# Second product of a routed expert layer: both weight parts in one 512-column matmul, with the weighting of the result shared between two engines

## The chip, the cores and the metric

The kernel runs on one core of one Trainium2 chip. The metric is the device time of one execution, in microseconds (us). A core has TensorE (PE in the profile, with its weight loads as PEld), VectorE (DVE), ScalarE (ACT), GpSimd (POOL) and a queue of transfers (SP). They run on their own and wait for each other on semaphores. SBUF is the working memory of 128 partitions; PSUM is the memory that TensorE writes to, here one tensor `bank` of 8 banks of 512 fp32 values a partition.

## The reference, cut to what matters

x is 8 x 256 rows of 256 features. An attention over 120 context rows is added to x; then each row goes through 2 of 8 experts, chosen by a gate:

```python
x = x + tanh(g_xattn) * attention(layernorm(x), ctx, ctx, mask, W_out, scale, log_C)
xn = layernorm(x)
top_w, top_idx = top_k(xn @ W_gate, 2); top_w = softmax(top_w)
for e in range(8):
    h = gelu(xn @ W_in[e] + b_in[e])        # 256 -> 1024
    y = h @ W_out[e] + b_out[e]             # 1024 -> 256
    out = out + combine[..., e, None] * y
return x + tanh(g_ffn) * out
```

## The kernel before, in words

**First half (to about 146 us).** The attention, the second normalisation and the gate run batch by batch; each row is sent twice, once per chosen expert, into a list of slots in device memory, with its weights and its row number beside it. At the end of it DVE writes `plan`: for each expert the first and the last of its tiles.

**Second half.** The slots of one expert are cut into tiles of 256 rows (`SLOT`). In this data there are 19 tiles, over 8 experts: 2, 3, 2, 2, 2, 3, 3 and 2. Each engine runs a loop over the tiles of an expert, inside a loop over pairs of experts, and reads the bounds of the inner loop from `plan` at each change of expert. Tiles are counted from 0 here.

Numbers are kept near fp32 precision by splitting each fp32 value into a high part (fp32r) and the rest (fp32r); a product is then high by high, high by low and low by high (`PARTS`).

For a tile t, TensorE does (`expert`, L986 to L1017):

- the first product (L997): 48 matmuls of 256 columns into banks 0 to 3, `HB`; each pair of 128 hidden features is released to ACT by `h_done`;
- four transposes of the next tile's rows (`turn_slots`, L841);
- the second product (L1013) into banks 6 and 7, `YB[s]`, one per 128 rows. First the high part of the activation, with both weight parts (32 matmuls), then its low part with the high weight part (16 matmuls). Before the first of each it waits for that piece of `hid_parts`: `gelu_high` for the high part and `hid_low` for the low part, each counted in four pieces of 256 hidden features. The last low piece is needed at the 45th of the 48 matmuls.

ACT does Gelu on each piece twice (L506): once into `hid_parts[:, 0]` in fp32r, once into `hid` in fp32. DVE subtracts them into `hid_parts[:, 1]` (L791, `low(m)`, m from 0 to 3).

DVE's order within a tile is written out by hand: `high_w_in` (L665) and `low_w_in` (L670), which split half of the next expert's first weight; `low(0)`; `high_w_out` (L675), the same for the second weight; `low(1)`; `turned(t + 1)` (L760, L762), the next tile's rows; `low(2)`; `low_w_out` (L680); `low(3)`; `meta` (L772 to L779), small operations that give the 256 rows' weights `wgt` and destinations; `keep_tail` (L767); then it waits for `y_done`, the end of the second product, adds the bias (L813, releasing `yb_read`), converts the destinations (L816), and multiplies by `wgt` (L819, releasing `y_sb_done`). The last expert's two tiles have no weights to split. POOL then adds the rows into `out` by two indirect transfers (L388), which DVE waits for by `y_sent` before it writes `y_sb` again.

Of the kernel before, what the change touches and what calls it, by code (L numbers as in the profile page):

```python
# [6 lines left out]
def flamingo_layer(nc, x, keys_dram, vals_dram, mask_cols, scalars, wo_t, w_gate, w_in, b_in,  # L7
                   w_out, b_out, out):
    f32 = mybir.dt.float32
    f32r = mybir.dt.float32r  # L10
# [4 lines left out]
    ALU = mybir.AluOpType  # L15
    ACT = mybir.ActivationFunctionType
    AX = mybir.AxisListType

    P = 128
    B, S, D = x.shape  # L20
# [9 lines left out]
    FC = F // P  # L30
# [14 lines left out]
    SS = SLOT // P  # L45
# [7 lines left out]
    HP = FC // 2  # L53
# [3 lines left out]
    with ExitStack() as stack:  # L57
        first_half = stack.enter_context(ExitStack())

        def sb(name, shape, dt=f32, until=stack):  # L60
            return until.enter_context(nc.sbuf_tensor(name, shape, dt))
# [53 lines left out]
        start = sb("start", [P, E])  # L115
# [3 lines left out]
        w_in_raw = pair_of(lambda i: sb(f"w_in_raw{i}", [P, DC, F]))  # L119
        w_out_raw = pair_of(lambda i: sb(f"w_out_raw{i}", [P, FC, D]))  # L120
        w_in_sb = [sb("w_in_sb0", [P, 2, DC, F], f32r)]
        w_out_sb = [sb("w_out_sb0", [P, 2, FC, D], f32r)]
        b_in_sb = sb("b_in_sb", [P, E, FC])
        b_in_now = pair_of(lambda i: sb(f"b_in_now{i}", [P, FC]))
        warm = sb("warm", [P, 1])
        b_out_sb = sb("b_out_sb", [P, E, D])
# [4 lines left out]
        wgt = sb("wgt", [P, SS])  # L131
        dest_f = sb("dest_f", [P, SS])
        dest_i = sb("dest_i", [P, SS], i32)
# [11 lines left out]
        wo_sb = sb("wo_sb", [P, DC, D], until=first_half)  # L145
        first_half.close()
        w_in_sb.append(sb("w_in_sb1", [P, 2, DC, F], f32r))
        w_out_sb.append(sb("w_out_sb1", [P, 2, FC, D], f32r))
        xs = sb("xs", [P, SS, PAY])
        xs_t = sb("xs_t", [P, 2, DC, SLOT], f32r)  # L150
        hid = sb("hid", [P, FC, SLOT])
        hid_parts = sb("hid_parts", [P, 2, FC, SLOT], f32r)
        y_sb = sb("y_sb", [P, SS, D])


        bank = stack.enter_context(nc.psum_tensor("bank", [P, 8, 512], f32))
# [9 lines left out]
        YB = [bank[:, 6 + s, :] for s in range(SS)]  # L166

        def sems(*names):
            return [sem(n) for n in names]
# [28 lines left out]
            "w_in_high", "w_out_high", "w_split", "second_out", "gelu_high", "gelu_full", "hid_low", "xs_high")  # L198
        b_in_done, xs_in, xs_free, tx_done, xs_t_done, h_done, y_done, y_sb_done = sems(
            "b_in_done", "xs_in", "xs_free", "tx_done", "xs_t_done", "h_done", "y_done", "y_sb_done")  # L200
        meta_step, yb_read, y_sent = sems("meta_step", "yb_read", "y_sent")

        x_view = x.rearrange("b (s p) d -> p (b s) d", p=P)
        slots_view = slots_dram.rearrange("(e t s p) w -> e t p s w", e=E, s=SS, p=P)
# [197 lines left out]
        def _(act):  # L402
# [94 lines left out]
            def expert(e, i):  # L497
                first = act.value_load(plan[0:1, bass.ds(e, 1)], min_val=0, max_val=MAXT)
                end = act.value_load(plan[0:1, bass.ds(e + E, 1)], min_val=1, max_val=MAXT)
                act.wait_ge(b_in_done, e + 1)  # L500
                with act.Fori(first, end) as t:
                    for m in range(0, FC, 2):
                        act.wait_ge(h_done, t * HP + (m // 2 + 1))
                        for out, done in ((hid_parts[:, 0], gelu_high), (hid, gelu_full)):
                            for k in range(2):
                                ins = act.activation(out[:, m + k, :], HB[m // 2][:, k * SLOT:(k + 1) * SLOT],  # L506
                                                     ACT.Gelu, bias=b_in_now[i][:, m + k:m + k + 1])
                            ins.then_inc(done, 1)

            act.wait_ge(plan_done, 1)  # L510
            act.activation(warm[:, :], scal2[:, 0:1], ACT.Gelu)
# [4 lines left out]
        def _(dve):  # L516
# [127 lines left out]
            def split_first():  # L644

                dve.wait_ge(w_in_in[0], 16)
                dve.tensor_copy(w_in_sb[0][:, 0, :, :], w_in_raw[0][:, :, :]).then_inc(w_in_high, 1)
                dve.wait_ge(w_out_in[0], 16)
                dve.tensor_copy(w_out_sb[0][:, 0, :, :], w_out_raw[0][:, :, :]).then_inc(w_out_high, 1)
                dve.wait_ge(w_in_high, 1)  # L650
                dve.tensor_tensor(w_in_sb[0][:, 1, :, :], w_in_raw[0][:, :, :], w_in_sb[0][:, 0, :, :], ALU.subtract)
                dve.wait_ge(w_out_high, 1)
                dve.tensor_tensor(w_out_sb[0][:, 1, :, :], w_out_raw[0][:, :, :], w_out_sb[0][:, 0, :, :], ALU.subtract
                                  ).then_inc(w_split, 1)

            def half_of_w_in(i, c):
                return [w[:, bass.ds(c, 1), :].squeeze(1) for w in (w_in_raw[i], w_in_sb[i][:, 0, :, :], w_in_sb[i][:, 1, :, :])]

            def half_of_w_out(i, c):
                return [w[:, bass.ds(c * HP, HP), :] for w in (w_out_raw[i], w_out_sb[i][:, 0, :, :], w_out_sb[i][:, 1, :, :])]  # L660

            def high_w_in(i, c, n, t):
                raw, high, _ = half_of_w_in(i, c)
# [117 lines left out]
            def expert(e, i, n, more=True):  # L781

                first = dve.value_load(plan[0:1, bass.ds(e, 1)], min_val=0, max_val=MAXT)
                end = dve.value_load(plan[0:1, bass.ds(e + E, 1)], min_val=1, max_val=MAXT)
                if more:
                    b_in_of(e + 1, 1 - i)
                n_next = n + 1 if i else n

                def low(m, t):
                    dve.wait_ge(gelu_full, t * HP + (m + 1))  # L790
                    dve.tensor_tensor(hid_parts[:, 1, 2 * m:2 * m + 2, :], hid[:, 2 * m:2 * m + 2, :],  # L791
                                      hid_parts[:, 0, 2 * m:2 * m + 2, :], ALU.subtract).then_inc(hid_low, 1)

                with dve.Fori(first, end) as t:
                    half = (t - first) % 2
                    if more:
                        high_w_in(1 - i, half, n_next, t)
                        low_w_in(1 - i, half, t)
                    low(0, t)
                    if more:  # L800
                        high_w_out(1 - i, half, n_next, t)
                    low(1, t)
                    turned(t + 1)
                    low(2, t)
                    if more:
                        low_w_out(1 - i, half, t)
                    low(3, t)
                    meta(e, t)
                    keep_tail(t + 1)
                    dve.wait_ge(y_done, t + 1)  # L810
                    dve.wait_ge(y_sent, t * (16 * SS) + 16)
                    for s in range(SS):
                        ins = dve.tensor_tensor(y_sb[:, s, :], YB[s][:, 0:D], b_out_sb[:, bass.ds(e, 1), :].squeeze(1),  # L813
                                                ALU.add)
                    ins.then_inc(yb_read, 1)
                    dve.tensor_copy(dest_i[:, :], dest_f[:, :])  # L816
                    dve.wait_ge(yb_read, t + 2)
                    for s in range(SS):
                        ins = dve.tensor_scalar(y_sb[:, s, :], y_sb[:, s, :], wgt[:, s:s + 1], None, ALU.mult)  # L819
                    ins.then_inc(y_sb_done, 1)  # L820

            dve.wait_ge(bias_in, 32)
# [13 lines left out]
        def _(pe):  # L836
# [149 lines left out]
            def expert(e, i):  # L986
                first = pe.value_load(plan[0:1, bass.ds(e, 1)], min_val=0, max_val=MAXT)
                end = pe.value_load(plan[0:1, bass.ds(e + E, 1)], min_val=1, max_val=MAXT)
                pe.wait_ge(plan_done, 1)

                with pe.Fori(first, end) as t:
                    pe.wait_ge(w_split, first + 1)
                    pe.wait_ge(xs_t_done, t + 1)
                    for m in range(FC):
                        for c in range(DC):
                            for w_part, x_part in PARTS:
                                ins = pe.matmul(HB[m // 2][:, (m % 2) * SLOT:(m % 2 + 1) * SLOT],  # L997
                                                w_in_sb[i][:, w_part, c, m * P:(m + 1) * P], xs_t[:, x_part, c, :],
                                                start=(c == 0 and (w_part, x_part) == PARTS[0]),
                                                stop=(c == DC - 1 and (w_part, x_part) == PARTS[-1]))  # L1000
                        if m % 2:
                            ins.then_inc(h_done, 1)
                    turn_slots(t + 1)
                    pe.wait_ge(yb_read, t + 1)
                    for h_part, w_parts in ((0, (0, 1)), (1, (0,))):
                        for m in range(FC):
                            if m % 2 == 0 and h_part == 0:
                                pe.wait_ge(gelu_high, t * HP + (m // 2 + 1))
                            elif m % 2 == 0:
                                pe.wait_ge(hid_low, t * HP + (m // 2 + 1))  # L1010
                            for s in range(SS):
                                for w_part in w_parts:
                                    ins = pe.matmul(YB[s][:, 0:D], hid_parts[:, h_part, m, s * P:(s + 1) * P],  # L1013
                                                    w_out_sb[i][:, w_part, m, :],
                                                    start=(m == 0 and h_part == 0 and w_part == 0),
                                                    stop=(m == FC - 1 and h_part == 1))
                    ins.then_inc(y_done, 1)  # L1017

            pe.wait_ge(rank_read, B)
# [54 lines left out]
```

## Time and profile before

| what | value |
|---|---|
| median of 3 runs | 393.19 us (392.96 to 393.81) |
| the profiled execution's own time | 393.26 us |
| its span, first to last instruction | 391.5 us |
| PE busy / DVE busy / ACT busy / POOL busy | 333.0 / 264.9 / 196.0 / 133.3 us |
| mean granted TensorE clock | 0.948 of full |

Engine times in rows are busy times; a matmul's own duration overlaps the next one's, so the spacing of matmuls is read from the length of a run of them. "Idle before" is how long the engine stood still just before a row, with what ended it. Times of rows count from the start of the span.

### The profile page before, as it was taken

How to read it: one execution, taken by the hardware profiler on the slowest of the kernel's cores; microseconds unless marked ns; L12 is line 12 of the kernel's file. 1: busy time of each engine (PE TensorE's matmuls, PEld its weight loads, DVE VectorE, ACT ScalarE, POOL GpSimd, SP SyncE). 2: the span in 40 equal slices, each digit the busy share in tenths (PEclk: the TensorE clock that was granted, in tenths of full speed). 3: DMA queues.
4: the chain of work that ended last, by engine and by line, in shares of the span. 5: the costliest groups of instructions: out<-in, count | busy, mean ns of one | idle time of the engine just before them, and what ended most of it. 6: DMA issues, size and time to landing. Idle time of an engine off the chain costs nothing.

```text
span 391.5 us, 9495 instructions
## 1 busy us (share of the span) xinstructions
PE 333.0 (85%) x3328; PEld 308.3 (79%) x3329; DVE 264.9 (68%) x711; ACT 196.0 (50%) x391; POOL 133.3 (34%) x169
## 2 busy tenths in 40 slices
PE   1799999999974008999999999999999999999970
PEld 0677777767752008999999999999999999999970
DVE  3736777766444905778876987869788868875550
ACT  1777788767910104346653456534566434664430
POOL 2512356643455820024332134320343212333113
PEclk9999999999986556999999999999999999999996
DMA  6996255227211125332765729456236622332222
GB/s 188 304 296 188 89 187 163 83 51 275 71 68 68 54 68 170 129 53 30 207 133 115 215 30 273 71 130 198 27 54 191 145 41 31 77 54 42 39 27 27
DMA packets 35028, 45.63 MB, mean 117 GB/s; under 512 B 3135, under 2 KB 30783, under 8 KB 34879
## 3 DMA queue, kind: packets, MB, share of 16 engines
q1 hardware_dynamic: 24184, 30.30, 26.2%
q0 software_dynamic: 7088, 9.51, 13.5%
q10 hardware_dynamic: 3735, 5.55, 4.6%
q8 instruction: 13, 0.21, 0.2%
q14 instruction: 8, 0.07, 0.1%
HBM read 29.49 MB, written 15.86 MB: 116 GB/s over the span
## 4 chain that ended last, share of the span: by engine, by line
PE 81%; DVE 6%; issue 4%; POOL 3%; DMA 3%; ACT 1%; POOLq 0%; SPq 0%; DVEq 0%
PE bank L997 28%; PE bank L1013 28%; PE bank L841 5%; PE bank L914 4%; PE bank L866 4%; PE bank L884 4%; PE bank L893 3%; PE bank L904 2%; PE bank L932 2%; POOL slot_rows L328 2%; DVE pay L584 1%; DMA x_all<-x 1%; DVE bn L522 1%; DMA xs<-slot_rows 1%; DMA slot_rows<-pay,slot_i 1%
## 5 line engine op out<-in xcount | busy, mean ns | idle before, releaser
L506 ACT ACTIVATE hid_parts<-bank,b_in_now 128x256 fp32r<-128x256 f32 x152 | 66.7, 512 | 131.1 <-PE bank L997 131.1
L388 POOL DMA_INDIRECT out<-y_sb,dest_i x38 | 66.3, 1745 | 178.7 <-DVE y_sb L819 172.9
L997 PE MATMUL bank<-xs_t,w_in_sb 128*128 128x256 f32 x912 | 113.3, 284 | 4.2 <-issue 2.7
L997 PEld LDWEIGHTS bank<-xs_t,w_in_sb 128*128 128x128 f32 x912 | 110.6, 191 | 5.9 <-issue 4.0
L1013 PE MATMUL bank<-w_out_sb,hid_parts 128*128 128x256 f32 x912 | 112.5, 282 | 0.0
L1013 PEld LDWEIGHTS bank<-w_out_sb,hid_parts 128*128 128x128 f32 x912 | 109.2, 189 | 0.0
L506 ACT ACTIVATE hid<-bank,b_in_now 128x256 f32<-128x256 f32 x152 | 67.5, 526 | 0.0
L791 DVE TENSOR_TENSOR hid_parts<-hid,hid_parts 128x512 fp32r<-128x512 f32 x76 | 51.8, 683 | 6.2 <-ACT hid L506 6.2
L328 POOL DMA_INDIRECT slot_rows<-pay,slot_i x32 | 38.4, 1201 | 10.2 <-issue 7.3
L433 ACT ACTIVATE probs<-bank,scal 120x1024 f32<-120x1024 f32 x32 | 34.6, 1125 | 4.5 <-PE bank L866 3.7
L443 ACT ACTIVATE probs<-probs,key_bias,scal 120x2048 f32<-120x2048 f32 x16 | 33.7, 2107 | 0.3
L866 PE MATMUL bank<-q_t,keys 32*120 32x256 f32 x384 | 28.1, 318 | 1.5 <-DVE q_t L555 1.5
L813 DVE TENSOR_TENSOR y_sb<-bank,b_out_sb 128x256 f32<-128x256 f32 x38 | 14.3, 419 | 22.1 <-PE bank L1013 20.8
L841 PE MATMUL bank<-ident,xs 128*128 128x128 f32 x80 | 12.5, 280 | 19.0 <-DMA xs<-slot_rows 19.0
L866 PEld LDWEIGHTS bank<-q_t,keys 32*120 32x120 f32 x384 | 23.1, 201 | 5.2 <-issue 4.3
L760 DVE CAST xs_t<-bank 128x512 fp32r<-128x512 f32 x20 | 13.8, 688 | 19.3 <-PE bank L841 19.3
L841 PEld LDWEIGHTS bank<-ident,xs 128*128 128x128 f32 x80 | 9.5, 144 | 19.1 <-issue 19.1
L311 POOL TENSOR_SCALAR ve<-mv 128x2 f32<-128x2 f32 x16 | 3.7, 231 | 60.3 <-DVE mv L526 60.2
L670 DVE TENSOR_TENSOR w_in_sb<-w_in_raw,w_in_sb x17 | 20.9, 1227 | 2.6 <-DVE w_in_sb L665 1.7
L680 DVE TENSOR_TENSOR w_out_sb<-w_out_raw,w_out_sb x17 | 20.7, 1218 | 0.0
L884 PE MATMUL bank<-probs,ones_pad 120*32 120x128 f32 x512 | 18.2, 285 | 0.8 <-ACT probs L443 0.8
L562 DVE RECIPROCAL inv_sum<-bank 128x128 f32<-128x128 f32 x8 | 7.7, 957 | 15.4 <-PE bank L884 14.5
(115 smaller groups left out, 332.8 us busy)
## 6 DMA issues: line engine op xcount, KB each, us to landing
w_in_raw<-w_in SPq DMA_DIRECT2D x6, 1024.0 KB, 5.9
w_out_raw<-w_out SPq DMA_DIRECT2D x6, 1024.0 KB, 9.3
xs<-slot_rows SPq DMA_DIRECT2D x20, 260.0 KB
slot_rows<-pad SPq DMA_DIRECT2D x16, 260.0 KB, 4.4
out<-x_all SPq DMA_DIRECT2D x8, 256.0 KB, 2.1
w_in_raw<-w_in ACTq DMA_DIRECT2D x2, 1024.0 KB, 5.9
w_out_raw<-w_out ACTq DMA_DIRECT2D x2, 1024.0 KB, 8.3
keys_raw<-keys_dram SPq DMA_DIRECT2D x8, 240.0 KB, 11.1
```

The source lines that it names most:

```text
L328: pool.indirect_dma_start(out=slots_dram, out_offset=bass.IndirectOffsetOnAxis(ap=slot_i[b % 2][:, k, s:s + 1], axis=0), in_=pay[b % 2][:, ...
L388: pool.indirect_dma_start(out=out, out_offset=bass.IndirectOffsetOnAxis(ap=dest_i[:, s:s + 1], axis=0), in_=y_sb[:, s, :], in_offset=None, ...
L433: act.activation(probs[:, b % 2, g * GH:(g + 1) * GH, :], SC[0:NK, 2 * (g % 2):2 * (g % 2) + 2, :].rearrange("k r (h q) -> k (r h) q", q=S ...
L443: act.activation(both, both, ACT.Exp, bias=key_bias[:, b:b + 1], scale=scal2[0:NK, 1:2]).then_inc(exp_done, 1)
L506: ins = act.activation(out[:, m + k, :], HB[m // 2][:, k * SLOT:(k + 1) * SLOT], ACT.Gelu, bias=b_in_now[i][:, m + k:m + k + 1])
L670: dve.tensor_tensor(low, raw, high, ALU.subtract)
L791: dve.tensor_tensor(hid_parts[:, 1, 2 * m:2 * m + 2, :], hid[:, 2 * m:2 * m + 2, :], hid_parts[:, 0, 2 * m:2 * m + 2, :], ALU.subtract).th ...
L841: ins = pe.transpose(dst[:, c * S + s * P:c * S + (s + 1) * P], src[:, s, c * P:(c + 1) * P], ident[:, :])
L866: ins = pe.matmul(SC[0:NK, 2 * (g % 2) + r, p * S:(p + 1) * S], k[rows, k_part, c * PH + p, :], q[rows, q_part, c, :], start=((k_part, q_p ...
L884: ins = pe.matmul(SV[r * ROWS:(r + 1) * ROWS, :], ones_pad[:, v, :], probs[:, b % 2, h, s * P:(s + 1) * P], start=(v == 0), stop=(v == SUM ...
L997: ins = pe.matmul(HB[m // 2][:, (m % 2) * SLOT:(m % 2 + 1) * SLOT], w_in_sb[i][:, w_part, c, m * P:(m + 1) * P], xs_t[:, x_part, c, :], st ...
L1013: ins = pe.matmul(YB[s][:, 0:D], hid_parts[:, h_part, m, s * P:(s + 1) * P], w_out_sb[i][:, w_part, m, :], start=(m == 0 and h_part == 0 a ...
```

## The change

The two parts of the second weight are laid side by side in SBUF, so that one matmul of 512 columns takes both: its columns 0 to 255 give the product with the high weight part, 256 to 511 that with the low part, each into its half of the same bank. The 32 matmuls of 256 columns of the high activation part become 16 of 512. The low activation part goes on into columns 0 to 255 with 16 matmuls of 256 columns. The result is then the sum of two halves of the bank. ACT multiplies the upper half by `wgt` into a new tile `y_low`; DVE multiplies the lower half by `wgt` and adds `y_low` in one operation; the bias is multiplied by `wgt` ahead of it into a new tile `b_wgt`, and added last. The copies that split the second weight write blocks of 256 values with gaps of 256 between them. Cut to its core:

```diff
-        w_out_sb = [sb("w_out_sb0", [P, 2, FC, D], f32r)]
+        w_out_sb = [sb("w_out_sb0", [P, FC, 2, D], f32r)]
...
+        y_low = sb("y_low", [P, SS, D])
+        b_wgt = sb("b_wgt", [P, SS, D])
...
 (ACT, at the end of each tile)
+                    act.wait_ge(meta_step, t * 5 + 5)
+                    act.wait_ge(y_done, t + 1)
+                    for s in range(SS):
+                        ins = act.activation(y_low[:, s, :], YB[s][:, D:2 * D], ACT.Copy, scale=wgt[:, s:s + 1])
+                    ins.then_inc(y_low_done, 1)
...
 (DVE, splits of the second weight)
-                return [w[:, bass.ds(c * HP, HP), :] for w in (w_out_raw[i], w_out_sb[i][:, 0, :, :], w_out_sb[i][:, 1, :, :])]
+                return [w[:, bass.ds(c * HP, HP), :] for w in (w_out_raw[i], w_out_sb[i][:, :, 0, :], w_out_sb[i][:, :, 1, :])]
...
 (DVE, at the end of each tile)
-                    dve.wait_ge(y_done, t + 1)
+                    dve.wait_ge(meta_step, 5 * t + 5)
+                    for s in range(SS):
+                        ins = dve.tensor_scalar(b_wgt[:, s, :], b_out_sb[:, bass.ds(e, 1), :].squeeze(1),
+                                                wgt[:, s:s + 1], None, ALU.mult)
+                    ins.then_inc(b_wgt_done, 1)
                     dve.wait_ge(y_sent, t * (16 * SS) + 16)
+                    dve.tensor_copy(dest_i[:, :], dest_f[:, :])
+                    dve.wait_ge(b_wgt_done, t + 1)
+                    dve.wait_ge(y_low_done, t + 1)
                     for s in range(SS):
-                        ins = dve.tensor_tensor(y_sb[:, s, :], YB[s][:, 0:D], b_out_sb[:, bass.ds(e, 1), :].squeeze(1),
-                                                ALU.add)
+                        ins = dve.scalar_tensor_tensor(y_sb[:, s, :], YB[s][:, 0:D], wgt[:, s:s + 1], y_low[:, s, :],
+                                                       ALU.mult, ALU.add)
                     ins.then_inc(yb_read, 1)
-                    dve.tensor_copy(dest_i[:, :], dest_f[:, :])
                     dve.wait_ge(yb_read, t + 2)
                     for s in range(SS):
-                        ins = dve.tensor_scalar(y_sb[:, s, :], y_sb[:, s, :], wgt[:, s:s + 1], None, ALU.mult)
+                        ins = dve.tensor_tensor(y_sb[:, s, :], y_sb[:, s, :], b_wgt[:, s, :], ALU.add)
                     ins.then_inc(y_sb_done, 1)
...
 (TensorE, second product)
-                    for h_part, w_parts in ((0, (0, 1)), (1, (0,))):
-                        for m in range(FC):
-                            if m % 2 == 0 and h_part == 0:
-                                pe.wait_ge(gelu_high, t * HP + (m // 2 + 1))
-                            elif m % 2 == 0:
-                                pe.wait_ge(hid_low, t * HP + (m // 2 + 1))
-                            for s in range(SS):
-                                for w_part in w_parts:
-                                    ins = pe.matmul(YB[s][:, 0:D], hid_parts[:, h_part, m, s * P:(s + 1) * P],
-                                                    w_out_sb[i][:, w_part, m, :],
...
+                    for m in range(FC):
+                        if m % 2 == 0:
+                            pe.wait_ge(gelu_high, t * HP + (m // 2 + 1))
+                        both = w_out_sb[i][:, m, :, :].rearrange("p k d -> p (k d)")
+                        for s in range(SS):
+                            pe.matmul(YB[s], hid_parts[:, 0, m, s * P:(s + 1) * P], both,
+                                      start=(m == 0), stop=False)
+                    for m in range(FC):
+                        if m % 2 == 0:
+                            pe.wait_ge(hid_low, t * HP + (m // 2 + 1))
+                        for s in range(SS):
+                            ins = pe.matmul(YB[s][:, 0:D], hid_parts[:, 1, m, s * P:(s + 1) * P],
+                                            w_out_sb[i][:, m, 0, :], start=False, stop=(m == FC - 1))
```

## Rows read from the trace of the kernel before

**Rows 1.** The page: busy times by engine, and the chain that ended last.
```profile
PE 333.0 (85%) x3328; PEld 308.3 (79%) x3329; DVE 264.9 (68%) x711; ACT 196.0 (50%) x391; POOL 133.3 (34%) x169
...
PE bank L997 28%; PE bank L1013 28%; PE bank L841 5%; PE bank L914 4%; PE bank L866 4%; PE bank L884 4%; PE bank L893 3%; PE bank L904 2%; PE bank L932 2%; POOL slot_rows L328 2%; DVE pay L584 1%; DMA x_all<-x 1%; DVE bn L522 1%; DMA xs<-sl
```
**Rows 2.** Windows: us, busy and count of PE, PEld, DVE, ACT, POOL, clock, DMA share, GB/s.
```profile
67.00:68.00 1.00, 1.00 (x7) 0.85 (x5) 0.52 (x2) 1.00 (x1) 0.00 (x0) 1.00 0.06 12
...
157.28:162.98 5.70, 5.70 (x50) 5.70 (x50) 4.49 (x11) 1.23 (x4) 0.00 (x0) 1.00 0.40 133
```
**Rows 3.** Timeline of the change to the fifth expert: start, length, engine, line, count, idle before.
```profile
258.78 0.27 PE L1013 MATMUL bank<-w_out_sb,hid_parts 128*128 128x256 f32 x1
259.30 0.75 DVE L813 TENSOR_TENSOR y_sb<-bank,b_out_sb 128x256 f32<-128x256 f32 x2 [1.26 <-PE bank L1013]
259.68 6.02 PE L997 MATMUL bank<-xs_t,w_in_sb 128*128 128x256 f32 x48 [0.63 <-issue]
260.09 0.62 DVE L819 TENSOR_SCALAR y_sb<-y_sb,wgt 128x256 f32<-128x256 f32 x2
262.52 0.17 DVE L642 COPY b_in_now<-b_in_sb 128x8 f32 x1 [1.82 <-issue]
265.89 5.88 PE L1013 MATMUL bank<-w_out_sb,hid_parts 128*128 128x256 f32 x48
269.80 0.69 DVE L791 TENSOR_TENSOR hid_parts<-hid,hid_parts 128x512 fp32r<-128x512 f32 x1
271.19 0.17 DVE L767 COPY tail<-xs 128x8 f32<-128x8 f32 x1
```
**Rows 4.** Timeline of the tile ahead of it, no change of expert.
```profile
247.16 5.77 PE L997 MATMUL bank<-xs_t,w_in_sb 128*128 128x256 f32 x48
248.77 0.84 ACT L506 ACTIVATE hid_parts<-bank,b_in_now 128x256 fp32r<-128x256 f32 x2 [5.75 <-PE bank L997]
249.96 1.23 DVE L670 TENSOR_TENSOR w_in_sb<-w_in_raw,w_in_sb  x1 [0.16 <-DVE w_in_sb L665]
253.13 5.93 PE L1013 MATMUL bank<-w_out_sb,hid_parts 128*128 128x256 f32 x48
253.41 0.69 DVE L760 CAST xs_t<-bank 128x512 fp32r<-128x512 f32 x1 [0.42 <-PE bank L841]
256.48 0.68 DVE L791 TENSOR_TENSOR hid_parts<-hid,hid_parts 128x512 fp32r<-128x512 f32 x1
```
**Rows 5.** Timeline of the first tile of the seventh expert.
```profile
326.13 5.88 PE L1013 MATMUL bank<-w_out_sb,hid_parts 128*128 128x256 f32 x48
329.69 0.69 DVE L791 TENSOR_TENSOR hid_parts<-hid,hid_parts 128x512 fp32r<-128x512 f32 x1
```
**Rows 6.** Timeline of TensorE, a projection of the first half.
```profile
66.69 1.67 PE L914 MATMUL bank<-wo_sb,att_t 128*128 128x256 f32 x7
```
**Rows 7.** One line's matmuls in such a projection: ns of one, least/median/most; first and last start.
```profile
L914 PE MATMUL bank<-wo_sb,att_t x8: 379/379/472, 41.1 to 42.7; 128*128 128x256 f32 x8
```
**Rows 8.** Groups of instructions by form: busy us, mean ns, idle before.
```profile
L680 DVE TENSOR_TENSOR w_out_sb<-w_out_raw,w_out_sb x17 | 20.7, 1218 | 0.0
...
L675 DVE CAST w_out_sb<-w_out_raw x17 | 12.5, 737 | 0.0
...
L574 DVE SCALAR_TENSOR_TENSOR x_all<-bank,scal,x_all 128x512 f32<-128x512 f32 x8 | 6.0, 752 | 11.0 <-PE bank L914 11.0
...
L568 DVE TENSOR_TENSOR att_t<-att_t,bank 128x512 f32<-128x512 f32 x8 | 5.5, 688 | 6.5 <-PE bank L904 6.5
...
L426 ACT ACTIVATE att_t<-bank 128x512 f32<-128x512 f32 x8 | 4.9, 608 | 1.3 <-PE bank L893 1.3
...
L406 ACT ACT_TABLE_LOAD x1 | 1.3, 1283 | 1.9 <-issue 1.9
L511 ACT ACT_TABLE_LOAD x1 | 1.3, 1283 | 0.0
```
**Rows 9.** Timeline of the end: DVE's wait for the last transfers.
```profile
387.73 0.06 DVE L833 MEMSET wgt<- 128x2 f32 x1 [6.47 <-DMA out<-y_sb,dest_i]
```

More of the change, by code:

```diff
@@ L147, in flamingo_layer @@
         w_in_sb.append(sb("w_in_sb1", [P, 2, DC, F], f32r))
-        w_out_sb.append(sb("w_out_sb1", [P, 2, FC, D], f32r))
+        w_out_sb.append(sb("w_out_sb1", [P, FC, 2, D], f32r))
         xs = sb("xs", [P, SS, PAY])
@@ L200, in flamingo_layer @@
             "b_in_done", "xs_in", "xs_free", "tx_done", "xs_t_done", "h_done", "y_done", "y_sb_done")
-        meta_step, yb_read, y_sent = sems("meta_step", "yb_read", "y_sent")
+        meta_step, b_wgt_done, y_low_done, yb_read, y_sent = sems(
+            "meta_step", "b_wgt_done", "y_low_done", "yb_read", "y_sent")
         x_view = x.rearrange("b (s p) d -> p (b s) d", p=P)
@@ L648, in split_first @@
                 dve.wait_ge(w_out_in[0], 16)
-                dve.tensor_copy(w_out_sb[0][:, 0, :, :], w_out_raw[0][:, :, :]).then_inc(w_out_high, 1)
+                dve.tensor_copy(w_out_sb[0][:, :, 0, :], w_out_raw[0][:, :, :]).then_inc(w_out_high, 1)
                 dve.wait_ge(w_in_high, 1)
@@ L652, in split_first @@
                 dve.wait_ge(w_out_high, 1)
-                dve.tensor_tensor(w_out_sb[0][:, 1, :, :], w_out_raw[0][:, :, :], w_out_sb[0][:, 0, :, :], ALU.subtract
+                dve.tensor_tensor(w_out_sb[0][:, :, 1, :], w_out_raw[0][:, :, :], w_out_sb[0][:, :, 0, :], ALU.subtract
                                   ).then_inc(w_split, 1)
@@ L1004, in expert @@
                     pe.wait_ge(yb_read, t + 1)
-                    for h_part, w_parts in ((0, (0, 1)), (1, (0,))):
-                        for m in range(FC):
-                            if m % 2 == 0 and h_part == 0:
-                                pe.wait_ge(gelu_high, t * HP + (m // 2 + 1))
-                            elif m % 2 == 0:
-                                pe.wait_ge(hid_low, t * HP + (m // 2 + 1))
-                            for s in range(SS):
-                                for w_part in w_parts:
-                                    ins = pe.matmul(YB[s][:, 0:D], hid_parts[:, h_part, m, s * P:(s + 1) * P],
-                                                    w_out_sb[i][:, w_part, m, :],
-                                                    start=(m == 0 and h_part == 0 and w_part == 0),
-                                                    stop=(m == FC - 1 and h_part == 1))
+                    for m in range(FC):
[11 more added lines that the diff above has]
+                                            w_out_sb[i][:, m, 0, :], start=False, stop=(m == FC - 1))
                     ins.then_inc(y_done, 1)
```

## The prediction

> **What bounds the kernel now.** I read the page first: PE is busy 85% of the span, and the chain that ended last runs through the two products of the experts for 56% of it [rows 1]. The windows show the granted clock at 1.00 in a second product and in a projection of the first half, so durations from both can be set side by side [rows 2]. Then the timeline of two neighbouring tiles. In the tile that opens an expert the 48 matmuls of the second product begin at 265.89 and run 5.88 us; with 0.28 for the last one's own length [rows 3] that is (5.88 - 0.28) / 47 = 0.119 us from one to the next. TensorE has no gap there but the 0.63 us at the change of expert. So a shorter second product is worth its full amount, as long as what it waits for comes in time.
>
> What comes in time is the second thing to read, and the reader should see how little room there is. The last low piece is made by `low(3)`, at 269.80 for 0.69, so it is there at 270.49 [rows 3]. It is needed at the 45th matmul: 265.89 + 44 x 0.119 = 271.13. The room is 0.64 us. DVE is not late through a wait: after `y_sb` it stands 1.82 us for register loads, and from there works without a pause to `low(3)` [rows 3]. Six tiles open an expert and have weights to split. In five of them, this one included, the room is about 0.6; in the sixth it is 326.13 + 5.24 - 330.38 = 1.0 [rows 5]. The tiles without a change of expert have more: 253.13 + 5.24 - 257.16 = 1.2, and DVE idles 0.42 ahead of `turned` [rows 4], which takes up that much of a delay. There are eleven such tiles up to the sixteenth; the last two tiles split no weights and have more room still.
>
> **The change, part by part.**
>
> *The wide matmuls.* Removed: 32 matmuls of 256 columns, 32 x 0.119 = 3.81 us a tile. Added: 16 of 512 columns. No fp32r matmul of 512 columns stands in the trace. Bounds: twice the narrow one, 0.238, when the spacing grows with the columns, and 0.213, 512 columns at the full clock of 2.4 GHz. The nearest row is the fp32 projection: seven matmuls of 256 columns in 1.67 us, each 0.379 long [rows 6, 7], so (1.67 - 0.379) / 6 = 0.215 each. That is just above 2 x 256 columns at 2.4 GHz (0.213): as if it ran as two passes, and hardly anything is lost between one matmul's columns and the next's. The narrow fp32r one loses 0.119 - 0.107 = 0.012. I take 0.216. The high part is then 16 x 0.216 = 3.46, a gain of 0.35 us a tile, 19 x 0.35 = 6.65 us in all.
>
> The Trainium skill ("TensorE: Matmul & The Clock Gate", Back-to-back issue gap) gives an isolated spacing of columns / 2.4 + 2.5 ns; by that rule the narrow matmul would take 0.109 and the pair merged would gain only 16 x 0.0025 = 0.04 us a tile, which speaks against this change: with the same waits worked out as below the sum would be -0.8 + 3.2 + 1.1 = +3.5 us. The trace shows 0.119 instead for the narrow one [rows 3], in a stream with a weight load for each.
>
> *ACT's part.* Two Copies of 256 elements from PSUM, behind all Gelus of the tile and ahead of the next ones. The pair is bounded by two Gelus, 0.84 [rows 4], and by one Copy of 512, 0.608 [rows 8]; I take 0.75. ACT has idled 5.75 before the next tile's first Gelu [rows 4], so nothing on ACT itself is late in a tile without a change of expert: the Copies end some 1.1 us after the last matmul's start, the first Gelu comes 1.7 after the next product's. At a change of expert the register loads now stand behind the Copies and move the first Gelu by up to 0.3; DVE itself reaches `low(0)` some 2 us after its Gelus are done there, which hides it. If that cover were gone, it would cost 0.3 in seven tiles.
>
> *DVE's part.* Before: it starts 259.30 - 258.78 = 0.52 after the last matmul's start, and `y_sb` is finished at 260.71 [rows 3], 1.41 later. After: the Copies start 0.33 behind the last matmul (the 12th matmul of the first product starts at 247.16 + 11 x 0.117 = 248.44, its Gelu at 248.77 [rows 4]), take 0.75, and the wait passes to DVE in some 0.15 (the idle time in front of L670, which waits for a semaphore too [rows 4]). So DVE starts 1.2 behind, 0.7 later than now. Its first pair reads PSUM: the like with three inputs took 752 ns against 688 for one with two at 512 elements [rows 8], so 0.80 for the pair in place of 0.75. The pair of bias additions reads SBUF with two sources; I take the pair of L813, 0.75, with 0.15 ahead of it, since the destinations' conversion no longer fills that gap. Sum 1.70 against 1.41. `b_wgt`, a pair like L819 (0.62), and the conversion (0.16) lie ahead of the wait. DVE ends `keep_tail` 0.87 after the end of `low(3)` [rows 3], so it is ready for the new pair 1.65 after it; where `low(3)` comes just in time, the Copies are done 0.05 + 0.36 + 1.2 = 1.6 after it. The two meet, and neither adds much to the other. DVE thus goes into the next tile 0.7 + 0.3 = 1.0 later than now; three more waits stand in its program, each with register work like that ahead of L665 and L670, so I take 1.1. Bounds: 0.9 (Copies at 0.61) and 1.3 (Copies at 0.84, and the register work of two waits in full).
>
> *What that lateness meets.* Queued behind it on DVE are the splits and all of the next tile's `low` pieces. The high part moreover ends 0.35 sooner, and so the last low piece is needed 0.35 sooner; resuming takes some 0.05. In the five tight tiles TensorE waits 1.1 + 0.35 + 0.05 - 0.6 = 0.9 us, in the sixth 0.5: 5.0 us together. In a tile without a change, 0.42 of the 1.1 goes into the idle time ahead of `turned`, and 0.68 + 0.40 = 1.08 stands against a room of 1.2: nothing lost, and only just. `yb_read` comes some 3 us behind the end of a tile and is needed after the whole next first product, 6 us: hidden. `y_sb_done` is 1.1 later; POOL's two transfers end 6.5 us behind it [rows 9] in a period of 12, so the next `y_sent` is hidden too. SP's weight loads start with `w_split`, up to 0.7 later, with more than a tile to spare: nothing.
>
> *The end.* Behind the last tile nothing covers DVE's lateness: +1.1 us, and then the two transfers as now [rows 9].
>
> *The split copies.* Their output gets gaps. I take no change from 0.737 us [rows 8]; the bound is the subtraction of the same size, 1.218 [rows 8], 0.48 more a tile.
>
> Sum: -6.65 + 5.0 + 1.1 = -0.5 us. The profiled execution took 393.26, near the median of 393.19; so 392.7.
>
> **The rivals.**
>
> *The lateness is mostly absorbed.* If DVE goes on only 0.6 later (Copies quicker, or register loads that run ahead of the end of `y_sb`), the tight tiles wait 0.4 each and the sixth nothing: 2.0, with 0.6 at the end: -6.65 + 2.6 = -4.0, 389.1. For it speaks that ACT and DVE are idle at the handover; against it, that each step of it has a row.
>
> *The wide matmul costs two narrow ones.* At 0.238 nothing is gained and the last piece is needed no sooner: 5 x 0.55 + 0.15 = 2.9 of waits, and 1.1 at the end: +4.0, 397.2. Each ns of spacing above 0.216 costs 16 x (19 - 6) = 208 ns, so this decides from 0.219: above it the change loses. For it: fp32r at 512 columns is nowhere in the trace. Against: the projection's 0.215.
>
> *The copies with gaps lose their fast form.* 0.48 more on DVE in each tile that splits: 6 x 0.48 = 2.9 in the tight ones, and about 0.25 in each of the others, where the room is used up, 11 x 0.25 = 2.7: +5.1 in all, 398.3. For it: L675 runs at nearly twice the rate of L680. Against: each run of 256 elements stays whole.
>
> *Copy and Gelu don't share a table.* Two loads of 1.28 [rows 8] a tile; one lies in ACT's and DVE's handover: 6 x 1.28 + 11 x 1.1 + 1.3 = +21, 414. Against it: the Copies of the first half stand among Tanh and Exp, and the whole trace has two loads [rows 8].
>
> *The wide matmul is far quicker,* down to what a narrow one takes, 0.119. Then 16 x 0.097 = 1.55 us more come off each high part, but 17 tiles wait for `low(3)` and keep of it only the 0.1 or so that they have left; the last two gain in full: 1.6 + 3.1 more, -5.2, 388.0. Against it: 0.215 for the two passes of the projection. The Trainium skill (same page and section) gives 131 ns for a matmul of 512 columns in a stream with weight loads, which is this case; no row undercuts 0.213 for 512 columns.
>
> **How the numbers follow.** A difference under 0.2% (0.8 us) can't be told from none. Forecast 0.52, its own range 391 to 394.5; within it 0.16 faster, 0.24 the same, 0.12 slower. Absorbed 0.16, far quicker 0.03: faster. Twice the narrow one 0.13, slow copies 0.11, tables 0.03: slower. 0.02 stays for the rest. Together 0.36 faster, 0.25 the same, 0.39 slower. The range of 8 in 10 goes from the absorbed case to the wide matmul's bound, 389.0 to 397.5; beyond it lie tables, slow copies at full price and the far quicker matmul.
>
> **What would show it.** Spacing of the 512-column matmuls 0.216; one table load for Gelu; Copies 0.75 a pair; DVE's first pair 1.2 behind the last matmul; the second product about 5.5 us in tiles without a change and, with a gap ahead of its last four matmuls, about 6.4 in five that open an expert; the gap released by DVE L791's line; L675 still 0.74. It is wrong if that gap is missing, if it stands in other tiles too, or if the spacing is above 0.22.

## The result, and the profile after

The changed kernel takes 397.29 us (median of 4 runs, 395.90 to 397.36) against 393.50 for the kernel before beside it. The ratio is 1.0084, with a 95% interval of 1.0051 to 1.0118: slower, by 2 to 4.6 us. The forecast was 392.7, no difference that can be told.

The profiled execution took 395.9, with a span of 393.9. Its first expert tile began 2.3 us sooner than that of the kernel before. I don't count that shift as the change's, as nothing tells it from the spread: over all its runs the unchanged kernel itself lies between 391.2 and 396.1. So I compare the profiles from the first matmul of tile 1 on. It stands at 162.81 before and at 161.04 after, the first two rows of the timelines below; from there to the end of the span it is 228.7 us before and 232.9 after: +4.2.

The chain's first line in the page of the kernel before, then page and groups of the changed kernel, answering to [rows 1, 8] (L1024 is the wide matmul, L1030 the low activation part, L1011 the first product, L828 and L833 DVE's two pairs, L820 the weighted bias):

```profile
PE 81%; DVE 6%; issue 4%; POOL 3%; DMA 3%; ACT 1%; POOLq 0%; SPq 0%; DVEq 0%
```
```profile
PE 331.8 (84%) x3024; PEld 293.2 (74%) x3025; DVE 282.1 (72%) x749; ACT 211.5 (54%) x429; POOL 137.4 (35%) x169
...
PE 72%; DVE 12%; issue 6%; POOL 3%; DMA 2%; ACT 2%; DVEq 2%; ACTq 0%; POOLq 0%; SPq 0%
PE bank L1011 24%; PE bank L1024 15%; PE bank L1030 8%; PE bank L855 4%; PE bank L898 4%; PE bank L880 4%; PE bank L928 4%; PE bank L907 3%; PE bank L918 2%; PE bank L946 2%; POOL slot_rows L331 2%; DVE hid_parts L799 2%; DVE pay L592 1%; D
...
L828 DVE SCALAR_TENSOR_TENSOR y_sb<-bank,wgt,y_low 128x256 f32<-128x256 f32 x38 | 16.6, 480 | 16.5 <-ACT y_low L515 16.1
L833 DVE TENSOR_TENSOR y_sb<-y_sb,b_wgt 128x256 f32<-128x256 f32 x38 | 14.4, 421 | 0.7
L683 DVE CAST w_out_sb<-w_out_raw x17 | 13.0, 763 | 0.0
L519 ACT ACT_TABLE_LOAD x1 | 1.3, 1283 | 0.0
```

In the chain that ended last, DVE has gone from 6% to 12%, with `hid_parts` among its lines, and "issue" from 4% to 6%. Those are the places to look first. Timeline of the changed kernel, TensorE, tile 1's start and then tile 8, the last of its expert, with the change to the fifth expert behind it (start, length, engine, line, count, idle before), answering to [rows 3, 4]. The row ahead of them is tile 1's start in the kernel before:

```profile
162.81 5.44 PE L997 MATMUL bank<-xs_t,w_in_sb 128*128 128x256 f32 x44
```
```profile
161.04 5.68 PE L1011 MATMUL bank<-xs_t,w_in_sb 128*128 128x256 f32 x46
...
253.01 3.97 PE L1024 MATMUL bank<-w_out_sb,hid_parts 128*128 128x512 f32 x16
256.82 2.06 PE L1030 MATMUL bank<-w_out_sb,hid_parts 128*128 128x256 f32 x16
259.79 0.98 PE L1011 MATMUL bank<-xs_t,w_in_sb 128*128 128x256 f32 x6 [0.92 <-issue]
```

Sixteen wide matmuls take 256.82 - 253.01 = 3.81 us, 0.238 each. In the kernel before, the 32 narrow ones of the same tile took 257.00 - 253.13 = 3.87 [rows 4]; the low activation part, which follows them, is this row:

```profile
257.00 2.05 PE L1013 MATMUL bank<-w_out_sb,hid_parts 128*128 128x256 f32 x16
```

The gain is 0.06 a tile, and not 0.35. Behind the tile, TensorE stands 0.92 where it stood 0.63 [rows 3]. DVE and ACT in the same stretch:

```profile
256.57 0.68 DVE L799 TENSOR_TENSOR hid_parts<-hid,hid_parts 128x512 fp32r<-128x512 f32 x1
...
257.96 0.17 DVE L775 COPY tail<-xs 128x8 f32<-128x8 f32 x1
258.18 0.61 DVE L820 TENSOR_SCALAR b_wgt<-b_out_sb,wgt 128x256 f32 x2
258.71 0.16 DVE L824 CAST dest_i<-dest_f 128x2 int32<-128x2 f32 x1
259.86 0.88 DVE L828 SCALAR_TENSOR_TENSOR y_sb<-bank,wgt,y_low 128x256 f32<-128x256 f32 x2 [0.99 <-ACT y_low L515]
260.77 0.76 DVE L833 TENSOR_TENSOR y_sb<-y_sb,b_wgt 128x256 f32<-128x256 f32 x2
262.95 0.37 DVE L650 COPY b_in_now<-b_in_sb 128x8 f32 x1 [1.42 <-issue]
```
```profile
258.92 0.84 ACT L515 ACTIVATE y_low<-bank,wgt 128x256 f32<-128x256 f32 x2 [4.34 <-PE bank L1030]
```

DVE is ready at 258.87 and waits 0.99 for ACT's two Copies. It finishes 2.93 us behind the last matmul's start, where it finished 1.93 behind it before: 1.0 later, as forecast. Not all of it is carried on: DVE's stop for its register loads is 1.42 here and was 1.82 [rows 3], so the copy behind it (L650) starts 4.35 behind the last matmul's start at 258.60, where that of the kernel before (L642) starts 3.74 behind it: 0.6 later. And here is what the prediction left out. `low(3)` ends at 256.57 + 0.68 = 257.25, and the next expert's first matmul comes at 259.79, 2.54 later. In the kernel before, those were 256.48 + 0.68 = 257.16 and 259.68 [rows 3, 4], 2.52. Last, a tile that opens an expert (tile 11), TensorE:

```profile
290.19 3.98 PE L1024 MATMUL bank<-w_out_sb,hid_parts 128*128 128x512 f32 x16
294.01 1.59 PE L1030 MATMUL bank<-w_out_sb,hid_parts 128*128 128x256 f32 x12
295.89 0.73 PE L1030 MATMUL bank<-w_out_sb,hid_parts 128*128 128x256 f32 x4 [0.29 <-DVE hid_parts L799]
```

The four last matmuls wait for `low(3)`, as foretold: 295.89 - 294.01 is 1.88, and twelve matmuls of 0.119 take 1.43.

### The profile page after: what moved, and what is told of

Its sections match the earlier page's. It is cut to its first block, busy times and chain, and to the rows that moved or that the text cites. A ratio compares the mean times of both kernels' runs of the same rounds, so it can differ in the third digit from the quotient of the medians.

```text
span 393.9 us, 9056 instructions
## 1 busy us (share of the span) xinstructions
PE 331.8 (84%) x3024; PEld 293.2 (74%) x3025; DVE 282.1 (72%) x749; ACT 211.5 (54%) x429; POOL 137.4 (35%) x169
## 3 DMA queue, kind: packets, MB, share of 16 engines
q10 hardware_dynamic: 3735, 5.55, 4.7%
## 4 chain that ended last, share of the span: by engine, by line
PE 72%; DVE 12%; issue 6%; POOL 3%; DMA 2%; ACT 2%; DVEq 2%; ACTq 0%; POOLq 0%; SPq 0%
PE bank L1011 24%; PE bank L1024 15%; PE bank L1030 8%; PE bank L855 4%; PE bank L898 4%; PE bank L880 4%; PE bank L928 4%; PE bank L907 3%; PE bank L918 2%; PE bank L946 2%; POOL slot_rows L331 2%; DVE hid_parts L799 2%; DVE pay L592 1%; DMA x_all<-x 1%; DVE w_out_sb L688 1%
## 5 line engine op out<-in xcount | busy, mean ns | idle before, releaser
L391 POOL DMA_INDIRECT out<-y_sb,dest_i x38 | 70.3, 1851 | 179.4 <-DVE y_sb L833 173.6
L1011 PE MATMUL bank<-xs_t,w_in_sb 128*128 128x256 f32 x912 | 114.5, 285 | 6.0 <-issue 4.5
L1011 PEld LDWEIGHTS bank<-xs_t,w_in_sb 128*128 128x128 f32 x912 | 111.3, 192 | 7.9 <-issue 5.9
L1024 PE MATMUL bank<-w_out_sb,hid_parts 128*128 128x512 f32 x304 | 75.7, 401 | 0.0
L1024 PEld LDWEIGHTS bank<-w_out_sb,hid_parts 128*128 128x128 f32 x304 | 55.8, 188 | 12.1
L515 ACT ACTIVATE y_low<-bank,wgt 128x256 f32<-128x256 f32 x38 | 16.0, 471 | 84.7 <-PE bank L1030 84.7
L331 POOL DMA_INDIRECT slot_rows<-pay,slot_i x32 | 38.5, 1202 | 10.2 <-issue 7.3
L1030 PEld LDWEIGHTS bank<-w_out_sb,hid_parts 128*128 128x128 f32 x304 | 38.9, 188 | 3.0 <-DVE hid_parts L799 1.2
L1030 PE MATMUL bank<-w_out_sb,hid_parts 128*128 128x256 f32 x304 | 39.9, 282 | 0.6 <-DVE hid_parts L799 0.5
L828 DVE SCALAR_TENSOR_TENSOR y_sb<-bank,wgt,y_low 128x256 f32<-128x256 f32 x38 | 16.6, 480 | 16.5 <-ACT y_low L515 16.1
```

The lines of the kernel that those rows point to most:

```text
L331: pool.indirect_dma_start(out=slots_dram, out_offset=bass.IndirectOffsetOnAxis(ap=slot_i[b % 2][:, k, s:s + 1], axis=0), in_=pay[b % 2][:, ...
L391: pool.indirect_dma_start(out=out, out_offset=bass.IndirectOffsetOnAxis(ap=dest_i[:, s:s + 1], axis=0), in_=y_sb[:, s, :], in_offset=None, ...
L1024: pe.matmul(YB[s], hid_parts[:, 0, m, s * P:(s + 1) * P], both, start=(m == 0), stop=False)
L1030: ins = pe.matmul(YB[s][:, 0:D], hid_parts[:, 1, m, s * P:(s + 1) * P], w_out_sb[i][:, m, 0, :], start=False, stop=(m == FC - 1))
```

## The experiments

Each was run beside the kernel before; ratios are to it, with the 95% interval.

**The spacing of matmuls by itself** (`spacing`), behind the last tile of the kernel before, one line per run of 24 with the columns, rows and type changed:

```diff
+            run(24, HB[0][:, :], lambda k: hid_parts[:, 0, k % FC, 0:P], lambda k: wt[:, 0, k % DC, 0:512])
+            run(24, HB[1][:, 0:256], ...)   # then 128; fp32 of 256; fp32r of 384; fp32r of 256 with 32 rows
```

> The kernel before, with six runs of 24 matmuls added behind the last tile on TensorE, each with its own 128-column weights (or 32 rows of them), written into banks nobody reads any more; what they compute is not used. By then ACT and POOL's transfers leave SBUF almost alone. Theory A, fp32r costs about 0.46 ns a column whatever stands beside it: 512 columns 0.235 us, 384 0.177, 256 0.118, 128 0.112 or so (the weight load), fp32 of 256 columns 0.216. Theory B, the traffic of DVE and ACT in the tiles slows an fp32r stream that would run at the full clock: 512 columns 0.216, 256 columns 0.110 here. The 32-row matmuls of 256 columns tell whether the number of rows matters: 0.110 if it does, 0.118 if not. Device time some 16 to 20 us above before, partly hidden by the last transfers.

Timeline of these runs (L1028), then the least, median and most ns of one for the first two and the fp32 one:

```profile
377.65 5.55 PE L1028 MATMUL bank<-w_in_sb,hid_parts 128*128 128x512 f32 x23
383.27 2.98 PE L1028 MATMUL bank<-w_in_sb,hid_parts 128*128 128x256 f32 x24
386.26 2.51 PE L1028 MATMUL bank<-w_in_sb,hid_parts 128*128 128x128 f32 x21
390.71 3.19 PE L1028 MATMUL bank<-hid 128*128 128x256 f32 x14
399.30 4.15 PE L1028 MATMUL bank<-w_in_sb,hid_parts 128*128 128x384 f32 x23
403.72 2.73 PE L1028 MATMUL bank<-w_in_sb,hid_parts 32*128 32x256 f32 x22
```
```profile
L1028 PE MATMUL bank<-w_in_sb,hid_parts x23: 392/397/401, 377.7 to 382.8; 128*128 128x512 f32 x23
L1028 PE MATMUL bank<-w_in_sb,hid_parts x24: 278/280/282, 383.3 to 386.0; 128*128 128x256 f32 x24
L1028 PE MATMUL bank<-hid x14: 379/379/380, 390.7 to 393.5; 128*128 128x256 f32 x14
```

Length less one duration, over the matmuls but one: fp32r 512 columns (5.55 - 0.40) / 22 = 0.234 us; 256 columns 2.70 / 23 = 0.117; 384 columns about 0.173; with 32 rows 0.117. The fp32 matmuls stand in the trace 2.81 / 13 = 0.216 apart. ACT did nothing in any of these runs, and DVE and POOL nothing in those of 384 and 128 columns and of 32 rows. The tiles, with all engines at work, have 0.119 and 0.238 over a whole run of matmuls, so at most 0.004 comes from what stands beside them or from the start of a run. Theory A holds: fp32r takes about 0.46 ns a column from 256 columns on. At 128 columns the spacing is 0.112, no longer by the columns; what sets it there no run separates. The run took 408.41 us, 15 above the kernel before, and 16 to 20 were expected.

The row that I leaned on [rows 6, 7] is of another kind of arithmetic, and its matmuls are no whole ones either. The program has 24 fp32 matmuls here, and the trace has 48 records for them, with the first and the last start 10.2 us apart:

```profile
L1028 PE MATMUL bank<-hid x48: 379/379/430, 388.7 to 398.9; 128*128 128x256 f32 x48
```

The projection of the first half has four matmuls a batch in the program and eight records in the trace [rows 7]. So one fp32 matmul of 256 columns takes two records, 0.43 us, 3.7 times the fp32r one. fp32r matmuls have one record each (24 for 24). The 0.215 of the prediction is half an fp32 matmul; that it lay so near 512 columns at 2.4 GHz said nothing on fp32r.

**The handover kept, the wide matmul undone** (`narrow_halves`):

```diff
-                            pe.matmul(YB[s], hid_parts[:, 0, m, s * P:(s + 1) * P], both,
-                                      start=(m == 0), stop=False)
+                            for k in range(2):
+                                pe.matmul(YB[s][:, k * D:(k + 1) * D], hid_parts[:, 0, m, s * P:(s + 1) * P],
+                                          both[:, k * D:(k + 1) * D], start=(m == 0 and k == 0), stop=False)
```

> The changed kernel, but each 512-column matmul as two of 256 columns into the two halves of the bank. All of the handover between ACT and DVE stays. If the wide matmul is worth only what its row shows (3.82 us against 3.88 for the high part of a tile), this is 1 us slower than the changed kernel, about +4.5 to +5 us on before, and the loss is all in the handover. Rival: the 512-column matmuls are themselves a cost (they hold TensorE's queue or slow the first product behind them); then this is faster than the changed kernel.

399.28, ratio 1.0143 (1.0091 to 1.0194), some 2 us above the changed kernel. The direction is as expected; its size is within the spread of the runs (396.3 to 400.6). Without any wide matmul the loss is all there, so it is in the handover.

**The wide matmul alone** (`wide_old_end`): the changed kernel with the old ending of a tile; the product with the low weight part is left out of the result.

> The wide matmuls alone, with the ending of a tile as in the kernel before: the upper half of the bank is left out of the result, no Copy on ACT, no weighted bias. Theory A (spacing per column unchanged): 16 matmuls at 0.235 against 32 at 0.118, a gain of 0.06 us a tile, -1.0 us in all, 392.5. Rival (the wide matmul costs something of its own outside its row): slower than before or equal. My forecast on record had -6.6 for this part alone.

392.93, ratio 1.0006 (0.9971 to 1.0042). The 1 us can't be told in the time, but it is in the profile: TensorE starts the wide matmuls of tile 8 at 253.09 and the low part at 256.90, 3.81. A cost of the wide matmuls outside their row, the rival, doesn't show. Of the 6.65 us that the prediction credited to it, about 1.1 are there.

**`low(3)` ahead of `low_w_out`**, in the changed kernel (`after_low3_first`) and in the one before (`before_low3_first`):

```diff
                     low(2, t)
+                    low(3, t)
                     if more:
                         low_w_out(1 - i, half, t)
-                    low(3, t)
```

> The changed kernel with low(3) moved ahead of low_w_out on DVE, so that the last low piece is there 1.1 us sooner. If DVE's lateness reaches TensorE through low(3) alone, by the waits in the tight tiles (1.4 us in the profile after) and by the register loads that TensorE does behind that wait at each change of expert (1.9 us more than before), both go: -3.3 us on the changed kernel and more, since the register loads hid behind nothing before either: about 391 to 392. Rival: the loss is at the end and in longer first products; then this gains under 1.5 us.

> The kernel before with low(3) moved ahead of low_w_out and nothing else. Theory A: at seven changes of expert TensorE stands 0.35 to 0.8 us more than the 0.1 between other tiles, since its register loads start only behind its last wait for low(3), 2.1 to 2.5 us ahead of the next expert's first matmul. With low(3) 1.1 us sooner these gaps go: -3.5 to -3.9 us, 389.5. Theory B, the register loads take their time wherever low(3) stands: no difference.

In the changed kernel: 392.57, ratio 0.9996 (0.9961 to 1.0031), where 391 to 392 were expected; that one line takes back as much as the change had cost. In the kernel before: 390.34, ratio 0.9930 (0.9898 to 0.9963), nearly 3 us where 3.5 to 3.9 were expected. Like against like, with `low(3)` first in both, the changed kernel is still 2.2 us behind by the medians: the line gives 4.7 us in one and 2.8 in the other, and only the 1.9 between them are part of the loss. TensorE's waits (us in total, times, longest) in the kernel before, in the changed one, in the one before with a later DVE (below), and then with `low(3)` first in the kernel before and in the changed one:

```profile
PE bank L997 <- issue: 2.7, 7, 0.6
```
```profile
PE bank L1011 <- issue: 4.5, 7, 1.0
```
```profile
PE bank L1002 <- issue: 4.0, 7, 1.0
```
```profile
PE bank L997 <- issue: 0.4, 2, 0.2
```
```profile
PE bank L1011 <- issue: 2.2, 3, 0.8
```

Seven times, once at each change of expert, TensorE stands for nothing that the profile shows. From the end of `low(3)` to the next expert's first matmul it is 2.46 to 2.52 us at three of the changes and 2.08 to 2.15 at the other four in the kernel before, and 2.49 to 2.54 and 2.09 to 2.14 at the same changes in the changed one: the matmul moves with `low(3)`. What fills that time is read from the program, as the profile has no row for it: the register loads of the next expert's bounds stand there behind the last wait for `hid_low`, and would begin when that wait ends. In `after_low3_first`, at the same change as above, `low(3)` ends at 254.59 and the matmul starts at 257.08: 2.49 once more. In `before_low3_first` it ends at 254.72, the matmul starts at 257.95, 3.23 behind it, and TensorE stands 0.20: `low(3)` is no longer what it waits for. So the last two wait lines hold most of the 2.2 us: in the changed kernel with `low(3)` first, three changes still wait for it, 1.8 us more than in the other.

**DVE's lateness alone** (`before_late_dve`): the kernel before with three idle additions on DVE behind the results of each tile.

```diff
                     ins.then_inc(y_sb_done, 1)
+                    for k in range(3):
+                        dve.tensor_tensor(late[:, k, :], late[:, k, :], late[:, k, :], ALU.add)
```

> The kernel before with three idle additions of 128x256 in SBUF on DVE behind the last operation of each tile, about 1.0 us, which is how much later DVE goes on in the changed kernel (2.93 us behind the last matmul against 1.93). Nothing else: no wide matmul, no Copies, the results leave as early as before. Theory A, the loss is DVE's lateness reaching TensorE through low(3), in the tight tiles and, a tile earlier, through the register loads behind its last wait: about 3.5 to 4 us from the second tile to the end, 397. Theory B, what costs is ACT's part or the reading of the bank by two engines: no more than 0.5 us on before.

395.08, ratio 1.0046 (1.0013 to 1.0078): +1.8, half of what I wrote down. The lateness does cost without any of the rest, and the wait line above shows by which way for most of it: 4.0 against 2.7. But no tile waited for `low(3)` in its second product. At the changes of expert the idle additions ran partly in the time in which DVE stood for its register loads, so `low(3)` was hardly later there.

**DVE takes both halves itself** (`wide_dve_end`), no part on ACT; then with `low(3)` first (`wide_dve_end_low3`); then both again with the wait for `y_sent` and the conversion between DVE's two pairs (`wide_dve_late_sent`, `wide_dve_late_sent_low3`). POOL waits for `yb_read` in place of `y_sb_done`. The last form:

```diff
+                    dve.wait_ge(y_done, t + 1)
+                    for s in range(SS):
+                        ins = dve.scalar_tensor_tensor(y_low[:, s, :], YB[s][:, D:2 * D], wgt[:, s:s + 1], b_wgt[:, s, :],
+                                                       ALU.mult, ALU.add)
+                    ins.then_inc(y_low_done, 1)
                     dve.wait_ge(y_sent, t * (16 * SS) + 16)
                     dve.tensor_copy(dest_i[:, :], dest_f[:, :])
                     dve.wait_ge(y_low_done, t + 1)
                     for s in range(SS):
                         ins = dve.scalar_tensor_tensor(y_sb[:, s, :], YB[s][:, 0:D], wgt[:, s:s + 1], y_low[:, s, :],
                                                        ALU.mult, ALU.add)
                     ins.then_inc(yb_read, 1)
```

> The changed kernel without ACT's part: DVE takes both halves of the bank itself, first upper half times the weight plus the weighted bias, then lower half times the weight plus that, and the results leave then. No wait for ACT, one pair of operations less behind it. y_sb ready 0.52 + 0.8 + 0.15 + 0.8 = 2.3 us behind the last matmul instead of 2.93. DVE's lateness falls from 1.0 to 0.35: if that is the cause, two thirds of the loss go, about 394. If the wide layout itself costs, it stays near 397.

> The same with low(3) ahead of low_w_out. The candidate to beat both: the 1 us of the wide matmuls kept, the gaps at the changes of expert gone, lateness 0.35 only. Theory A: 389 to 390, about the same as the kernel before with low(3) first, since 0.35 at the end and in the tight tiles takes back part of the 1 us.

395.53, ratio 1.0088 (1.0057 to 1.0119), and 392.12, ratio 0.9985 (0.9958 to 1.0013). Both missed, by 1.5 and by 2 to 3 us. The timeline of DVE in the first of them shows a likely reason: in this tile the weighted bias, put behind the wait for the last tile's transfers, begins 1.66 us late, and so do all that follow; there are two such waits, 3.3 us together.

```profile
199.32 0.61 DVE L816 TENSOR_SCALAR b_wgt<-b_out_sb,wgt 128x256 f32 x2 [1.66 <-DMA out<-y_sb,dest_i]
```

> As wide_dve_end, but DVE's wait for the last tile's transfers (y_sent) and the conversion stand between its two pairs, as late as they can, not ahead of the weighted bias. In wide_dve_end that wait ended at 199.32, 1.66 us long, in one tile, and a like one in another. If it is what kept that kernel at 395.5, this one gives 394 or less: lateness 0.25 to 0.35 against the kernel before, 1 us gained by the wide matmuls, 0.4 lost at the end. Rival, the wide layout or two readings of the bank cost something of their own: no change, 395.5.

> The same with low(3) ahead of low_w_out. All causes found taken away but the 0.4 at the end and the longer DVE work: between 389.5 and 390.5, level with the kernel before with low(3) first (390.34). If the wide matmuls were worth what the prediction said, 5 us less than that.

392.42, ratio 0.9989 (0.9968 to 1.0009), and 388.67, ratio 0.9889 (0.9847 to 0.9931). The first held (394 or less), 3.1 us below `wide_dve_end`, so the early wait was the reason. The second came out 0.8 below its 389.5 to 390.5. It is the fastest version of the study, 4.5 us below the kernel before and some 8.6 below the changed one. Its interval overlaps that of `before_low3_first`, so the share of the wide matmuls in it isn't shown by the times.

**The same stretch in every profile.** From the first matmul of tile 1 to the end of the span, us, one profiled execution each:

| kernel | stretch |
|---|---|
| before | 228.7 |
| changed | 232.9 |
| `narrow_halves` | 233.3 |
| `wide_old_end` | 228.2 |
| `before_late_dve` | 230.3 |
| `after_low3_first` | 227.9 |
| `before_low3_first` | 225.9 |
| `wide_dve_late_sent_low3` | 224.5 |

This leaves out the first half and its spread, and goes the same way as the medians wherever their intervals are clear of 1. `narrow_halves` is only 0.5 above the changed kernel, `wide_old_end` 0.5 below the kernel before, each where 1.0 was expected. The fastest version is 1.3 ahead of `before_low3_first`, about what the wide matmuls gave; with one execution of each that is a sign and no proof.

## Why the prediction was wrong, step by step

The sum was -0.5 us; the profiles show +4.2 from tile 1 on, the ratio +3.3.

- **The wide matmul: the step that failed.** I took 0.216 us from the fp32 projection; it is 0.234 in a long run and 0.238 over the sixteen of a tile. The term is -1.1 us in place of -6.65. By itself this turns the forecast: the rival "costs two narrow ones" said that above 0.219 the change loses. I gave it 0.13. Its price of 0.238 is what the tiles show, but that its 397.2 meets the measured 397.29 is in part luck: it had 2.9 us of waits in the tight tiles and nothing at the changes of expert, and the profiles show 1.5 and 1.9. The 0.215 was a misread row besides: "as if it ran as two passes" took it for a whole fp32 matmul of 256 columns, and it is one of two records of such a matmul. What spoke for that rival stood in the trace: the narrow fp32r spacing of 0.119 is 1.11 times its columns' time, and I read the surplus as a fixed loss per matmul rather than as a rate, though one size alone can't tell the two apart. The rule of the Trainium skill ("TensorE: Matmul & The Clock Gate", Back-to-back issue gap) of columns / 2.4 + 2.5 ns gives an estimate of 0.216 for 512 columns; the measured fp32r spacing of 0.234 disagrees with it.
- **DVE's lateness: right for the end of `y_sb`,** 1.0 against 1.1. At two of the changes of expert (ahead of tiles 5 and 9) only 0.6 was carried on, as DVE's stop for its register loads became 0.4 shorter; this I had only as a rival. The Copies took 0.84 as a pair (0.75 assumed), DVE's first pair 0.88 (0.80), and the gap ahead of the second 0.03 (0.15).
- **The tight tiles: right in mechanism, mis-sized.** Three of six wait (tiles 2, 7 and 11), about 0.5 us each, 1.5 in all, not 5.0. With no gain in the high part, the 0.35 "needed sooner" goes, which makes 2.9; most of the rest went because the other three (5, 9 and 14) begin behind a stop of TensorE that is 0.3 to 0.4 longer than before, which gives DVE that time back, and because in two of them DVE came less late. Their room shrank to 0.13 to 0.8 and was not used up.
- **Tiles without a change of expert: wrong.** "Nothing lost, and only just" looked only at matmuls that wait. In the last tile of an expert the room of 1.2 was no room: behind the last low piece come 2.5 us of TensorE's own work ahead of the next expert (2.1 at some changes), register loads by the order of its program, of which the matmuls cover only a part. Each delay of `low(3)` there is paid in full: +1.9 us over seven changes by the starts of matmuls, 2.7 to 4.5 in all by the waits. I had seen the gap of 0.63 and its label "issue", and didn't ask what it was behind.
- **The end: right,** about +1.2 against +1.1.
- **The split copies and ACT's table: right.** 763 ns against 737 [rows 8], and one table load for Gelu, as before.
- **A rest of 0.5 us** lies in first products (tiles 3, 8 and 12 among them, the ones behind the three tiles that waited, are 0.1 longer). I have no cause for it; it stays open.

Together: -1.0 + 1.5 + 1.9 + 0.5 + 1.2 = +4.1.

## What to carry to other kernels

Before a row is used as the price of an operation, its count is to be held against the program: here one fp32 matmul made two records. A single size of an operation gives no split between a fixed cost and a rate; the price of a doubled size then ranges from twice to less, and only a row of the same data type narrows it. Where a loop's bounds are loaded at its end, the room in front of a wait is to be measured to the first instruction of the next loop, not to the next matmul: what stands behind the wait in the engine's program counts too. Before sharing a result between two engines, look for the late link of the next round (here one 0.68 us subtraction behind a 1.2 us one that nobody waited for so soon), since moving that is worth more than the share.

## What the runs showed of the hardware

fp32r matmuls with 128-column weights are spaced 0.117 us at 256 columns, 0.173 at 384 and 0.234 at 512, at 256 columns also with 32 rows in place of 128, all with ACT at rest and at a granted clock of 1.00. An fp32 matmul of 256 columns shows as two records 0.216 apart and takes 0.43, 3.7 times the fp32r one. At a change of expert TensorE's first matmul comes 2.1 or 2.5 us behind the end of the last `low(3)`, if that is the late link. ACT's Copy and Gelu alternated 19 times with a single table load.
